# Causal attention inside a two-layer kernel: tiles ordered by key blocks instead of by batch, opened by 64 matmuls of constants

## The diff under test

The list `order` is turned around: all four batches' tiles with four key blocks, then all those with three, two and one. The wait for `wo` is moved from the opening to the first use of the weight. In its place stand 64 matmuls of constants (128x128, bf16), whose result, in the bank `p_m`, nobody reads.

```diff
@@ phase_attention
     LF = LV + PL
+    WARM = 64
...
-        order = [b * TB + t for b in range(B) for t in reversed(range(TB))]
+        order = [b * TB + t for t in reversed(range(TB)) for b in range(B)]
...
         @block.tensor
         def _(pe):
-            pe.wait_ge(w_ld, 16)
+            for _ in range(WARM):
+                pe.matmul(p_m[:, 0:P], st.cb[:, 0, :], st.cb[:, 2, :], start=True, stop=True)
...
                 n = at(k, 3)
                 if n is not None:
+                    if n == 0:
+                        pe.wait_ge(w_ld, 16)
                     pe.wait_ge(on_ok, n + 1)
```

## The computation

```python
Qr = _rope(Qh, cos, sin)
Kr = _rope(Kh, cos, sin)
scores = jnp.einsum('bhqd,bhkd->bhqk', Qr, Kr) * DH ** (-0.5)
causal = jnp.triu(jnp.ones((t, t), dtype=bool), 1)
scores = jnp.where(causal, jnp.finfo(scores.dtype).min, scores)
pattern = jax.nn.softmax(scores, axis=-1)
heads = jnp.einsum('bhqk,bhkd->bqhd', pattern, Vh).reshape(b, t, d)
return heads @ Wo.T
```

## Baseline

| | |
|---|---|
| median of 3 runs (lowest to highest) | 1728.84 us (1723.04 to 1733.73) |
| profiled execution, time and span | 1725.44 us, 1723.5 us |
| attention stage, from the issue of `wo` to the last copy of `y` | 1193.7 to about 1477.5 us |
| granted clock, 1193.7 to 1265.6 (batch 1) | 0.75 |
| granted clock, 1265.6 to 1333.0 (batch 2) | 0.92 |
| granted clock, 1333.0 to 1401.0 (batch 3) | 0.92 |
| granted clock, 1401.0 to 1479.0 (batch 4 and the end) | 0.91 |
| TensorE busy, 1193.7 to 1479.0 | 263.51 of 285.3 us |
| VectorE busy, same stretch | 154.23 us |

### Profiler output for the unedited kernel

How to read it: one execution, slowest core, us unless ns; L and a number is a source line. 1 busy time by engine, 2 the same in 40 slices (tenths; PEclk the granted TensorE clock), 3 DMA queues, 4 the chain that set the end, 5 groups by cost and what they waited for, 6 DMA issues and landing times. The chain is left out here.

```text
span 1723.5 us, 50139 instructions
## 1 busy us (share of the span) xinstructions
PE 1261.4 (73%) x17016; PEld 890.6 (52%) x17018; DVE 902.7 (52%) x3051; ACT 574.0 (33%) x1508; POOL 613.4 (36%) x684
## 2 busy tenths in 40 slices
PE   4755104887456544999999998086999999289994
PEld 2445104775342213777777776054756666146663
DVE  3464595655884212455555444543555565356664
ACT  3521001433431111333333333233345445333333
POOL 0010101364115772666666666154111111134443
PEclk9855555898857766999999999588789899599997
DMA  2079991000002335999999765400000000100001
GB/s 80 0 125 63 181 403 58 1 1 6 1 2 98 121 133 170 270 233 233 236 231 232 152 109 80 146 19 7 2 2 2 2 2 2 74 0 0 0 0 49
DMA packets 117349, 151.81 MB, mean 88 GB/s; under 512 B 43280, under 2 KB 96784, under 8 KB 117008
## 3 DMA queue, kind: packets, MB, share of 16 engines
q1 hardware_dynamic: 66432, 93.93, 21.8%
q0 software_dynamic: 27648, 34.21, 11.7%
q10 hardware_dynamic: 23184, 22.57, 4.3%
HBM read 140.97 MB, written 69.47 MB: 122 GB/s over the span
## 5 line engine op out<-in xcount | busy, mean ns | idle before, releaser
L1339 POOL DMA_INDIRECT sum_dram<-ex_y,ex_idx x160 | 249.3, 1558 | 162.5 <-DVE ex_y L1457 103.1
L1399 PE MATMUL ex_p_gv<-ex_w,ex_xt 128*128 x640 | 217.4, 462 | 3.4 <-DMA ex_w<-in_w_x 3.4
L1410 PE MATMUL ex_p_y<-ex_w,ex_ht 128*128 x640 | 164.1, 379 | 0.0
L1452 DVE TENSOR_TENSOR ex_h<-ex_sg,ex_p_gv 128x176 f32<-128x176 f32 x160 | 54.0, 338 | 177.3 <-ACT ex_sg L1431 177.3
L1410 PEld LDWEIGHTS ex_p_y<-ex_w,ex_ht 128*128 128x128 f32 x640 | 121.4, 190 | 41.6
L1399 PEld LDWEIGHTS ex_p_gv<-ex_w,ex_xt 128*128 128x128 f32 x640 | 109.9, 192 | 38.0 <-issue 4.5
L1789 ACT ACTIVATE at_pt<-at_p_r 128x1024 f32<-128x1024 f32 (+3 forms) x128 | 90.0, 704 | 118.2 <-PE at_p_r L1865 112.8
L1742 POOL TENSOR_SCALAR_AFFINE_SELECT at_pt<-at_pt 128x512 f32<-128x512 f32 x64 | 40.8, 637 | 235.2 <-ACT at_pt L1789 235.2
L1865 PE MATMUL at_p_r<-at_q,ad_kt 32*128 32x128 f32 x1280 | 114.7, 311 | 3.3 <-DVE ad_qa L1761 3.0
L1754 DVE TENSOR_REDUCE at_off<-at_p_r 128x2 f32<-128x768 f32 (+2 forms) x96 | 66.1, 689 | 85.5 <-PE at_p_r L1834 85.1
L1283 POOL DMA_INDIRECT xs_dram<-dp_stg,dp_posu x96 | 92.7, 965 | 48.9 <-issue 25.9
(11 more groups left out here) (262 smaller groups left out, 2693.8 us busy)
## 6 DMA issues: line engine op xcount, KB each, us to landing
ex_w<-in_w_x SPq DMA_DIRECT2D x160, 608.0 KB
xs_dram<-zeros SPq DMA_DIRECT2D x40, 538.0 KB, 7.4
ex_xs<-xs_dram ACTq DMA_DIRECT2D x160, 134.5 KB
kvb_dram<-kvb SPq DMA_DIRECT2D x4, 1088.0 KB
mkv<-kvb_dram SPq DMA_DIRECT2D x64, 68.0 KB
sum_dram<-zeros SPq DMA_DIRECT2D x8, 538.0 KB, 8.1
cb_more<-sum_dram SPq DMA_DIRECT2D x8, 512.0 KB
sum_dram<-ex_y,ex_idx POOLq DMA_INDIRECT x160
```

What stands on the lines that cost most here:

```text
L1339: pool.indirect_dma_start(sum_dram[k % NS], bass.IndirectOffsetOnAxis(idx[k % YB][:, 0:1], 0), y[k % YB][:, :], None, compute_op=ALU.add). ...
L1399: last = pe.matmul(p_gv[k % 2][:, 0:2 * FE], xt[:, k % 2, c, :], w_[:, ds(w, 1), c * 2 * FE:(c + 1) * 2 * FE].rearrange("p o f -> p (o f)" ...
L1410: last = pe.matmul(p_y[k % 2][:, 0:D], ht[:, k % 2, c, :], w_[:, ds(w, 1), own].rearrange("p o f -> p (o f)"), start=c == 0, stop=c == KF - 1)
```

## On the chip

New time over old: 0.9849, so faster.

The changed kernel takes 1701.22 us (median of 4 runs, 1699.29 to 1704.21) where the kernel before, run beside it, takes 1726.63 us (4 runs): 25.4 us less, a ratio of 0.9849 with a 95% interval of 0.9812 to 0.9887. The profiled executions differ by 22.9 us (1725.44 and 1702.53 us).

What follows compares the result with a forecast made beforehand. TensorE was taken to bound the attention stage, except at the opening and the jumps. Terms -15 (jumps), +1 and -1 (opening) and +3 (one-block groups) gave about -12 us: 1716 us, 8 times in 10 between 1702 and 1731.

Steps and rivals of the forecast that it cites:

- the opening: Start of the attention stage: constants raise the clock, it falls again in gaps; 1 us lost, one in four 6 to 8 won.
- the jumps: Three places where a batch ends on one key block and the next opens on four: removing them saves 15 us.
- a jump with a fall: One step from one key block to four where the clock halves: 2.1 us idle plus 4.2 us slower work.
- the charge for sixteen one-block groups in a row: End of the attention stage in the new order: the clock may fall to half there, 2 to 3 us charged.

## Review

### Why the prediction was wrong

The forecast was 1716 us, some 12 us less than before; measured were 1701.22 us, 25.4 us less, just outside the range of 1702 to 1731.

**The main cause was named rightly, and its size was nearly right.** The order by key blocks removes three places, the jumps, where a batch ended on one key block and the next opened on four. There TensorE waited for VectorE's long maxima, and at two of three its clock then fell to half for 10.2 us, in the traced execution of the kernel before. The forecast put 15 us on them. The new order alone, with no constants and the weight awaited at the opening, took 1699.03 us, a ratio of 0.9811 (0.9764 to 0.9859): as much as the whole change with 0.9849 (0.9812 to 0.9887). Its attention stage lasted 265.0 us against 283.8. The opening was like before (0.5 us longer); between the rise of the clock and the last group's scores, the stretch with the jumps, 16.3 us were gone, and at the end 3.0 (13.3 us and not 16.3 from the start of the last group's scores). With one jump put back, by going from four key blocks to one for two batches and then again for the other two, idle time of 2.6 us and the fall of the clock came back at that place, and the stage grew from 261.5 to 273.6 us, of which some 8.6 us belong to the jump; the forecast had 6.3 for a jump with a fall, and here the clock fell twice. In the four traces with the old order the clock fell at 10 of 12 jumps; in the three traces without a jump it never fell between the opening and the end. Most of the gain is clock, not idle time: with the new order alone the same matmuls are busy 12.3 us less (263.5 to 251.2), and idle time falls by 6.5 us.

**The step that failed is the charge for sixteen one-block groups in a row.** In the kernel before, the clock was 0.77 in the window from 1460 to 1470, with TensorE busy 9.66 of 10 us. The forecast read this fall as a sign that one-block groups are too little work, and added 3 us. But the last scores had started at 1461.24, and the fall, at about 1465.7, came when the pipeline was already draining: no more scores came, only what was left of the last groups. In the changed kernel 30 us of one-block groups ran with TensorE busy 29.42 us at clock 1.00, and the end stayed at full clock too, so that it took 12.3 us where before it took 16.3: 4 us won for 3 us charged. The loss on the one-block groups was none; the 4 us at the end are in part luck of the execution. There the clock fell late with the new order alone, fell with one jump, and held in two traces of the old order, one with the constants and one of the unchanged kernel.

**The opening was half right.** The clock rose under the constants and fell again in the gaps of 3.25 and 2.99 us, as forecast. The forecast's sum held 1 us lost and 1 us won here, no net change; its own chances (one in four for 6 to 8 us won, else 1 us lost) come to about 1 us won. Of the stage's 22.3 us, after 16.3 for the jumps (as with the new order alone) and 4.0 for the end, 2.0 are left for the opening. They are not the constants': without them, but with the late wait, the stage took 261.2 us and not 261.5. What pays is that the weight is awaited at its first use, so that the scores can start 2.4 us sooner (2.47 us into the stage with the wait and no constants, 0.04 with neither); the constants then spend 6.1 us and, in these traces, win about as much by an earlier rise of the clock. A forecast that had split the two parts could have counted the wait: in the kernel before the first scores start at 1196.24, 2.5 us after the stage's start at 1193.7.

By parts: jumps 16.3 for 15, end and one-block groups 4.0 won for 3 charged, opening 2.0 for 0: 22.3 and not 12 us in the traces. The medians differ by 3 us more, which is within the spread of the kernel before (1723.04 to 1733.73 us in the four runs beside the changed kernel).

**What stays open.** The constants and the late wait with the old order had a median of 1714.78 us in 8 runs, a ratio of 0.991 (0.9871 to 0.9949), although the two executions of it that were traced had stages of 283.3 and 286.2 us with falls at two and at three jumps. Its faster executions (1711 to 1716 us, mean granted clock 0.84 where the slower had 0.83) were not traced. So a part of the whole change's gain may be had without the order, in some executions, and where is not shown. The new order and the late wait without the constants took 1696.16 us (1690.56 to 1702.29), and only the slowest of these four executions was traced: whether the constants cost time in the others is not shown either.

### What to carry to other kernels

Where a pipeline's light steps meet heavy ones of another engine, look for the place where TensorE waits a few tenths of a microsecond several times over. The waits may cost less than the clock that falls behind them: here 2.1 us of waits, and 4.2 us more where the clock fell. Sort the work so that its weight changes in one direction only; here that removed three such places, and no run showed a cost. Before adding matmuls to raise the clock, count the gaps that follow them, and test the other parts of the change without them.

### What was not expected of the hardware

- TensorE can stay at the lower clock for long while it is almost always busy: 19.7 us at 0.50 with no idle time in the first trace of the kernel before (1208.8 to 1228.5), and 101.8 us with 93.2 busy in the second, on another chip. The page "TensorE: Matmul & The Clock Gate" of the Trainium skill, section "What's actually happening", says that the throttled state is the default and that "activity releases the throttle". The constants agree with it: in the changed kernel the clock was up when the 64 matmuls had ended (0.58 over their 6.14 us, and the next score row took 1.14 us, where at half clock it takes 2.09). The two stretches at half clock show that a high busy share in the profile does not yet mean that the clock rises.
- The same jump let the clock fall or not: within one trace of the kernel before it fell at the first two and held at the third, though the waits were the same (0.32, 0.46, 0.68 and 0.68 us). With the constants and the old order it held at the first and fell at the others in one trace, and fell at all three in another.
